# A four-layer graph kernel: the attention layer's first sources start beside the recurrent layer's last tail, and the last chunk's weights are made by ScalarE and out of PSUM

## The chip, the cores and the metric

One core of one Trainium2 chip runs the whole program. The metric is the device time of one execution in microseconds; the kernel before took 1584.54 us, the median of three runs (1582.51 to 1585.18). Engines: PE is TensorE (matrix products), DVE VectorE, ACT ScalarE, POOL GpSimd, SP the engine that issues most DMAs.

## The reference

N = 4096 nodes with 128 features, and a dense stored matrix `adj` of 4096 x 4096. Four layers follow each other, each with a residual and a layer norm over the features:

```
x = norm(x + relu(deg^-1 * A' @ x @ W.T + b))                  # layer 0, averaging
x = norm(x + GRU(relu((adj @ x) @ W_msg.T + b_msg), x))        # layer 1, recurrent
x = norm(x + attention(x, adj))                                # layer 2, 4 heads of 32
x = norm(x + S(adj) @ (x @ W + B))                             # layer 3, distance
```

The attention layer has, for source n and target m, `C = alpha_src[n] + alpha_dst[m]`, `tau = adj[n, m] * exp(max(0.2 C, C))`, divides tau by its sum over the sources, multiplies by adj once more and sums the weighted projections of the sources. The distance layer's S is `exp(-(1/r - 1/mu)^2 / (2 sigma^2))` for 0 < r = adj < 0.5 and 0 elsewhere.

## The kernel before

**Tiling.** 4096 nodes are 8 chunks of 512 (`NCH`, `CH`) and 32 tiles of 128 (`NT`). Targets go by chunk, sources by tile; `adj` comes in blocks of 4 source tiles (1 MB) into a ring of four. Everything is fp32.

**Recurrent layer.** For each chunk PE sums `adj @ x` over 8 blocks (L474), and among the blocks of the next chunk it does the tail of the chunk before: message, gates, residual, transposes, and `l1_attend`, the projection for the attention layer, written to PSUM banks 1 and 2: per node 128 features, 4 source and 4 target logits. ACT takes the exps of the logits into `en` = exp(s), `wn` = exp(-0.8 s) and `vm` (`l1_exp`), DVE multiplies the projections by `en` into `gat` (`l1_attend`). Beside it DVE and ACT make the sensitivities S of the blocks 1, 3, 5 and 7 of each chunk for the distance layer ("kept": cut, seed, refine, sense = square and exp, store to DRAM); they live in `work`, in the places that `tau` (slots 0 to 3) and `tau2` have later, so that slot j of `tau2` may be written only after the store of kept tile j (`kp_out[j]`).

**Attention layer.** For each chunk of targets and each source tile nt (one step): DVE makes four tau tiles, one a head, from the live target row in banks 0 to 3, the source's `wn` and the adj tile (L1496). Where a head is "masked" (head 3 always, head 2 in odd tiles and in the four tiles of `EXTRA`) the tau is taken in a form that needs extra sums. ACT squares the adj tile (`a_sq`, L1053) and the masked tau (L1058, L1061), POOL multiplies the other tau tiles by adj (L437). PE does in this order: denominators (`l2_den`, bank 5), low sums (`l2_low_sums`, bank 7), numerators of the step before (`l2_num`, bank 4). Each has four slots (`NTAU`): DVE waits for the denominators, POOL and ACT for the numerators of four steps ago. A tile of `EXTRA` adds two low sums on PE. The tail of a chunk is spread over the next: `l2_tail_low` at step 2, `l2_combine` at 11, normalise at 15, transposes at 16, `l2_project` at 18, `l2_keep_h` on DVE at 20.

**The hand-over.** PE's stationary operands of the attention layer are small constants: `wd_h`, `wd_m`, `wd_a` (columns for denominators), `wg`, `wg_h`, `neg_h`, `wgx` (weighted projections). DVE makes all of them in `l2_weights`, after the last chunk's `l1_attend`, with about 40 instructions; then it waits for the kept stores and starts step 0. PE waits for `l2_consts` and the first tau. ACT does the last kept tile's square and exp (L883, L887) and its store, then `l1_keep_xt` (L920), the last `l1_exp`, then `l2_live` (L1007), which copies the first chunk's target row to banks 0 to 3. POOL's `l1_keep_x` (L425) adds a bias to the last normalised chunk. Each engine's order is written out by hand, so an instruction waits behind all earlier ones of its engine.

## Time and profile before

| | |
|---|---|
| median of three runs | 1584.54 us |
| profiled execution | 1582.04 us, its span 1579.9 us |
| PE, DVE, ACT, POOL busy | 1509.4, 1403.5, 1048.5, 851.4 us |
| attention layer, PE's first product to its chunk 1 | 598.5 to 686.9 us |
| one later attention chunk | 91.8 us |

The profile comes from one execution, a little faster than the median. Busy time is an average over stages with different limits; a row with a wait says how long the engine stood idle before the instruction and who released it. Matrix products overlap, so the busy time of PE counts the time in which at least one is in flight.

### The profile page before, as it was taken

What the parts mean: (1) busy time and instruction counts of PE and PEld (TensorE: products, weight loads), DVE (VectorE), ACT (ScalarE), POOL (GpSimd) and SP (SyncE); (2) the same over time, 40 slices, a digit from 0 to 9 for tenths busy, and PEclk for the clock granted to TensorE, in tenths of its full rate; (3) what the DMA queues carried; (4) which work ended last, traced back from release to release, by engine and by line L of the source; (5) the groups of instructions that cost most, each with busy time, mean ns of one, the idle gap of its engine ahead of it and who ended that gap; (6) DMA issues with size and microseconds to landing.
All of it is one profiled execution on the core that took longest, in us unless ns stands there. A gap on an engine that the chain in (4) does not pass through costs nothing.

```text
span 1579.9 us, 23684 instructions
## 1 busy us (share of the span) xinstructions
PE 1509.4 (96%) x8582; PEld 604.0 (38%) x8582; DVE 1403.5 (89%) x2039; ACT 1048.5 (66%) x1286; POOL 851.4 (54%) x303
## 2 busy tenths in 40 slices
PE   8999999899999968999999999999999999899997
PEld 3544454344444432333333333333333333444443
DVE  4777678899999979999999999999999999799894
ACT  2344445999999975555656565665656566988883
POOL 2443442011111118999999999999999996000000
PEclk9999999999999988999999999999999999999999
DMA  9878888888888851432332333223233225688871
GB/s 366 337 277 329 316 305 321 313 326 319 319 319 319 321 211 56 124 107 92 108 107 107 107 107 102 89 104 113 102 107 107 81 97 218 262 303 305 308 297 46
DMA packets 48858, 326.11 MB, mean 206 GB/s; under 512 B 5249, under 2 KB 5378, under 8 KB 10626
## 3 DMA queue, kind: packets, MB, share of 16 engines
q1 hardware_dynamic: 42576, 281.23, 49.0%
q10 hardware_dynamic: 6194, 43.61, 7.0%
q8 instruction: 67, 1.10, 0.3%
q14 instruction: 21, 0.17, 0.0%
HBM read 280.71 MB, written 44.11 MB: 206 GB/s over the span
## 4 chain that ended last, share of the span: by engine, by line
PE 68%; DVE 13%; ACT 12%; issue 4%; DMA 2%; POOL 0%; ACTq 0%; DVEq 0%; SPq 0%
PE ps L474 15%; PE ps L710 15%; PE ps L660 11%; PE ps L673 11%; PE ps L753 6%; ACT work L883 3%; DVE work L1569 2%; DVE ring L1568 2%; ACT work L887 2%; PE ps L690 2%; PE ps L661 1%; ACT work L877 1%; DVE work L1369 1%; DMA ring<-in_adjT_dram 1%; PE ps L662 1%
## 5 line engine op out<-in xcount | busy, mean ns | idle before, releaser
L437 POOL TENSOR_TENSOR work<-work,ring 128x1024 f32<-128x1024 f32 (+1 forms) x256 | 708.2, 2818 | 34.7 <-DVE work L1496 32.8
L1496 DVE SCALAR_TENSOR_TENSOR work<-ps,wn,ring 128x512 f32<-128x512 f32 x1024 | 677.6, 746 | 3.0 <-issue 1.9
L710 PE MATMUL ps<-work,gat 128*32 128x512 f32 x1216 | 301.6, 593 | 0.0
L660 PE MATMUL ps<-work,en 128*1 128x512 f32 x1024 | 265.4, 594 | 9.8 <-DVE work L1496 9.8
L673 PE MATMUL ps<-work,gat 128*32 128x512 f32 x512 | 262.5, 594 | 7.3 <-ACT work L1061 7.3
L661 PE MATMUL ps<-work,wd_h 128*2 128x512 f32 x512 | 262.5, 594 | 0.0
L662 PE MATMUL ps<-work,wd_m 128*3 128x512 f32 x512 | 262.5, 594 | 0.0
L690 PE MATMUL ps<-ring,wd_a 128*3 128x512 f32 x512 | 262.3, 594 | 0.0
L710 PE MATMUL ps<-work,wp 128*32 128x512 f32 x512 | 261.3, 592 | 0.0
L474 PE MATMUL ps<-ring,xb 128*128 128x512 f32 x512 | 234.4, 610 | 0.0
L753 PE MATMUL ps<-work,xt 128*128 128x512 f32 x512 | 226.8, 601 | 6.8 <-ACT work L1113 4.4
L474 PE MATMUL ps<-ring,xa 128*128 128x512 f32 x512 | 227.1, 599 | 5.2 <-DMA ring<-in_adjT_dram 5.2
L425 POOL TENSOR_TENSOR xa<-stage,bc 128x512 f32 x8 | 38.9, 4858 | 288.2 <-DVE stage L1230 288.2
L1058 ACT ACTIVATE work<-work 128x512 f32<-128x512 f32 x256 | 158.9, 621 | 36.7 <-DVE work L1496 35.1
L753 PEld LDWEIGHTS ps<-work,xt 128*128 128x128 f32 x512 | 97.2, 193 | 128.6 <-issue 115.6
L474 PEld LDWEIGHTS ps<-ring,xb 128*128 128x128 f32 x512 | 99.0, 197 | 117.2 <-issue 117.2
L1053 ACT ACTIVATE t<-ring 128x512 f32<-128x512 f32 x128 | 80.7, 630 | 94.4 <-PE ps L710 94.4
L474 PEld LDWEIGHTS ps<-ring,xa 128*128 128x128 f32 x512 | 96.3, 192 | 119.8 <-issue 115.2
L677 PE MATMUL ps<-work,attd 128*32 128x512 f32 x256 | 130.9, 593 | 0.0
L710 PE MATMUL ps<-work,t 128*32 128x512 f32 x256 | 130.7, 592 | 0.0
L710 PEld LDWEIGHTS ps<-work,gat 128*32 128x32 f32 x1216 | 67.8, 110 | 120.3 <-issue 112.2
L673 PEld LDWEIGHTS ps<-work,gat 128*32 128x32 f32 x512 | 53.5, 110 | 138.5 <-issue 104.0
(240 smaller groups left out, 2878.8 us busy)
## 6 DMA issues: line engine op xcount, KB each, us to landing
ring<-in_adjT_dram SPq DMA_DIRECT2D x152, 1024.0 KB, 6.9
ring<-in_adj_dram SPq DMA_DIRECT2D x64, 1024.0 KB, 4.9
s_kept<-work ACTq DMA_DIRECT2D x40, 1024.0 KB, 7.3
work<-s_kept SPq DMA_DIRECT2D x40, 1024.0 KB, 5.0
vnext<-v_rows SPq DMA_DIRECT2D x7, 1024.0 KB, 9.7
out_dram<-stage SPq DMA_DIRECT2D x8, 256.0 KB, 5.5
xt<-in_x_T_dram ACTq DMA_DIRECT2D x1, 1536.0 KB, 7.3
xa<-in_x_nat_dram SPq DMA_DIRECT2D x1, 1024.0 KB, 12.4
```

Of the source, the lines that this page charges most:

```text
L437: nc.gpsimd.tensor_tensor(tau2[:, nt % NTAU, 0:k, :], tau[:, nt % NTAU, 0:k, :], a.unsqueeze(1).broadcast_to([P, k, CH]), ALU.mult).then_i ...
L474: last = mm(to, x[:, jt * P:(jt + 1) * P], ring[:, b % RING, t, :], start=(jt == 0), stop=(jt == NT - 1))
L660: mm(bank[5][h * FO:h * FO + 1, :], en[:, nt, h:h + 1], tau[:, slot, h, :], **flags)
L661: mm(bank[5][HALF * FO:HALF * FO + 2, :], wd_h[:, nt, :], tau[:, slot, HALF, :], **flags)
L662: mm(bank[5][MASKED * FO:MASKED * FO + 3, :], wd_m[:, nt, :], tau[:, slot, MASKED, :], start=(nt == 0), stop=False).then_inc(l2_den_read, 1)
L673: mm(bank[7][0:FO, :], g_m, tau2[:, slot, MASKED, :], **flags)
L677: mm(bank[7][2 * FO:3 * FO, :], neg_h[:, nt // 2 * FO:(nt // 2 + 1) * FO], tau2[:, slot, HALF, :], start=False, stop=(nt == NT - 1))
L690: last = mm(bank[5][MASKED * FO:MASKED * FO + 3, :], wd_a[:, nt, :], a, start=False, stop=(nt == NT - 1))
L710: last = mm(bank[4][h * FO:(h + 1) * FO, :], g, tau2[:, slot, h, :], **flags)
L753: last = mm(sum_bank(c), xt[:, jt * P:(jt + 1) * P], inv[:, b, t * CH:(t + 1) * CH], start=(b == order[0] and t == 0), stop=(b == order[-1 ...
L1058: fn(tau2[:, slot, MASKED, :], tau[:, slot, MASKED, :], ACT.Square).then_inc(l2_c_sq, 1)
L1496: v.scalar_tensor_tensor(out=tau[:, nt % NTAU, h, :], in0=bank[h], scalar=wn[:, nt, h:h + 1], in1=a, op1=ALU.mult, op0=ALU.is_lt if h == M ...
```

## The change

The second kernel computes the same. `LATE` = 28 splits the source tiles: 0 to 27 come from chunks 0 to 6 of the recurrent layer, 28 to 31 from the last.

- DVE makes the columns for tiles 0 to 27 (`l2_columns`) after `kept_refine` of the last kept tile, ahead of `l1_argument`; the wide weights for tiles 0 to 27 (`l2_weights`) after `l1_finish`; then it does steps 0 and 1, then the last `l1_attend`, a memset of bank 7, and steps 2 to 31.
- The last `l1_attend` of PE goes to banks 6 and 7. Of the weights for tiles 28 to 31, DVE makes two kinds directly from these banks, ACT two as exps of the logits, and ACT copies the other six after its adj square for source 9. PE waits for them ahead of step 28 (`l2_late`), and for the memset of bank 7 ahead of the first low sums (`l2_ready` 2).
- ACT copies the live target row first, then the transposed x, the kept tile's square, the last exps, the kept tile's exp, and its store.
- The waits for the four kept stores sit at the first four uses of `tau2`, one each. POOL's last `l1_keep_x` comes after its step 0.
- `EXTRA` is (2, 10, 18, 26) instead of (4, 12, 20, 28), and the four tiles' constants are made in one instruction each kind. `l2_keep_h` sits after step 23 instead of 20.

The diff, cut to its core:

```diff
+LATE = NT - TPC
 HALF = 2
 ODD = NT // 2
-EXTRA = (4, 12, 20, 28)
-PLAIN = ((2, NT, 4), (0, NT, 8))
+EXTRA = (2, 10, 18, 26)
+PLAIN = ((0, NT, 4), (6, NT, 8))
...
+        def with_logits(t0, t1, last):
+
+            pair = ps[:, 6:8, 0:2 * (F + 2 * HEADS)] if last else ps[:, 1:3, 0:2 * (F + 2 * HEADS)]
+            return pair.rearrange("p b (t k) -> p b t k", t=2)[:, :, :, t0:t1]
...
+            def l1_keep_x(c):
                 pool.wait_ge(l1_norm, c + 1)
                 nc.gpsimd.tensor_tensor(tiles(xa[:, chunk(c)]), tiles(stage[:, :]),
                                         bc[:, R_B2:R_B2 + F].unsqueeze(1).broadcast_to([P, TPC, F]), ALU.add)\
                     .then_inc(l1_x_kept, 1)

+            with pool.Fori(0, NCH - 1) as c:
+                l1_keep_x(c)
...
-                    if not (first and nt < NTAU):
+                    if first and nt < NTAU:
+                        pool.wait_ge(kp_out[nt], 16 * NCH)
+                    else:
                         pool.wait_ge(l2_mult, c * NT + (nt - NTAU + 1))
                     a = ring[:, nt // TPB % RING, nt % TPB, :]
                     nc.gpsimd.tensor_tensor(tau2[:, nt % NTAU, 0:k, :], tau[:, nt % NTAU, 0:k, :],
                                             a.unsqueeze(1).broadcast_to([P, k, CH]), ALU.mult).then_inc(l2_sq_g, 1)
-
-            for j in range(KEPT):
-                pool.wait_ge(kp_out[j], 16 * NCH)
+                    if first and nt == 0:
+                        l1_keep_x(NCH - 1)
+
...
+                to = (bank[6], bank[7]) if c == NCH - 1 else (bank[1], bank[2])
                 for t in range(TPC):
-                    last = mm(bank[1 + t // 2][:, t % 2 * wide:(t % 2 + 1) * wide],
+                    last = mm(to[t // 2][:, t % 2 * wide:(t % 2 + 1) * wide],
...
+                if not tail and nt == LATE:
+                    pe.wait_ge(l2_late, 1)
...
                     pe.wait_ge(l2_low_taken, c)
+                elif nt == 0:
+                    pe.wait_ge(l2_ready, 2)
...
-            pe.wait_ge(l2_consts, 1)
+            pe.wait_ge(l2_ready, 1)
...
+                if last:
+                    fn(wd_m[:, LATE:NT, 0:1].rearrange("p (b t) k -> p b t k", b=2),
+                       with_logits(F + MASKED, F + MASKED + 1, True), ACT.Exp, scale=0.2).then_inc(l1_exps, 1)
+                    fn(wd_h[:, LATE + 1:NT:2, 0:1], with_logits(F + HALF, F + HALF + 1, True)[:, :, 1, :],
+                       ACT.Exp, scale=0.2).then_inc(l1_exps, 1)
+
+            def l2_late_constants():
+                act.wait_ge(l1_g, NCH)
+                act.wait_ge(l1_exps, 3 * NCH + 2)
+                odd = gat[:, :].rearrange("p (t f) -> p t f", f=P)[:, LATE + 1:NT:2, HALF * FO:(HALF + 1) * FO]
+                fn(wd_h[:, LATE:NT:2, 0:1], en[:, LATE:NT:2, HALF:HALF + 1], ACT.Copy)
+                fn(wd_h[:, LATE + 1:NT:2, 1:2], en[:, LATE + 1:NT:2, HALF:HALF + 1], ACT.Copy, scale=-1.0)
+                fn(wd_m[:, LATE:NT, 1:2], en[:, LATE:NT, MASKED:MASKED + 1], ACT.Copy, scale=-1.0)
+                fn(wd_a[:, LATE:NT, 1:2], en[:, LATE:NT, MASKED:MASKED + 1], ACT.Copy)
+                fn(wd_a[:, LATE + 1:NT:2, 2:3], en[:, LATE + 1:NT:2, HALF:HALF + 1], ACT.Copy)
+                fn(neg_h.rearrange("p (t f) -> p t f", f=FO)[:, LATE // 2:, :], odd, ACT.Copy, scale=-1.0)\
+                    .then_inc(l2_late, 1)
...
-            kept_sense(NCH - 1, 3)
-            kept_store(NCH - 1, 3)
-            l1_keep_xt(NCH - 1)
-            l1_exp(NCH - 1)
...
                 slot = nt % NTAU
+                if first and nt < NTAU:
+                    act.wait_ge(kp_out[nt], 16 * NCH)
...
-            act.wait_ge(l1_g, NCH)
+                    if first and nt == 2 * TPB:
+                        l2_late_constants()
+
+            act.wait_ge(l1_g, NCH - 1)
             l2_live(0, first=True)
-            for j in range(KEPT):
-                act.wait_ge(kp_out[j], 16 * NCH)
+            l1_keep_xt(NCH - 1)
+            kept_square(NCH - 1, 3)
+            l1_exp(NCH - 1)
+            kept_exp(NCH - 1, 3)
+            kept_store(NCH - 1, 3)
...
+                if final:
+                    for b in range(2):
+                        t = LATE + 2 * b
+                        v.tensor_tensor(wg.rearrange("p (t f) -> p t f", f=FO)[:, t:t + 2, :], heads[:, b, :, MASKED, :],
+                                        wd_m[:, t:t + 2, 0:1].broadcast_to([P, 2, FO]), ALU.mult).then_inc(l2_consts, 1)
+                        last = v.tensor_scalar(wg_h[:, t // 2 * FO:(t // 2 + 1) * FO], heads[:, b, 1, HALF, :],
+                                               wd_h[:, t + 1, 0:1], None, ALU.mult)
...
-            l1_chunk(NCH, kept=False)
-            l1_attend(NCH - 1)
...
-                    if tail and nt == 20:
+                    if tail and nt == 23:
...
+            odd = heads[:, 1:LATE:2, HALF * FO:(HALF + 1) * FO]
+            e_m, w_m = en[:, 0:LATE, MASKED:MASKED + 1], wn[:, 0:LATE, MASKED:MASKED + 1]
+            e_h, w_h = en[:, 1:LATE:2, HALF:HALF + 1], wn[:, 1:LATE:2, HALF:HALF + 1]
+            g_m, g_n, g_h = (x.rearrange("p (t f) -> p t f", f=FO) for x in (wg, neg_h, wg_h[:, :]))
...
+            def l2_columns():
...
+                    v.memset(wd_a[:, a:b:d, 2:3], 0.0).then_inc(l2_consts, 1)
...
+                x, d = EXTRA[0], EXTRA[1] - EXTRA[0]
+                e_x, w_x = en[:, x:LATE:d, HALF:HALF + 1], wn[:, x:LATE:d, HALF:HALF + 1]
+                v.tensor_tensor(wd_h[:, x:LATE:d, 0:1], e_x, w_x, ALU.mult).then_inc(l2_consts, 1)
+                v.tensor_scalar(wd_h[:, x:LATE:d, 1:2], e_x, -1.0, None, ALU.mult).then_inc(l2_consts, 1)
+                v.tensor_copy(wd_a[:, x:LATE:d, 2:3], e_x).then_inc(l2_consts, 1)
+                v.tensor_scalar(g_n[:, 0:LATE // 2, :], odd, -1.0, None, ALU.mult).then_inc(l2_consts, 1)
...
+            def l2_weights():
+
+                x, d = EXTRA[0], EXTRA[1] - EXTRA[0]
+                g_x, w_x = heads[:, x:LATE:d, HALF * FO:(HALF + 1) * FO], wn[:, x:LATE:d, HALF:HALF + 1]
+                v.tensor_tensor(g_m[:, 0:LATE, :], heads[:, 0:LATE, MASKED * FO:], w_m.broadcast_to([P, LATE, FO]),
+                                ALU.mult).then_inc(l2_consts, 1)
+                v.tensor_tensor(g_h[:, 0:LATE // 2, :], odd, w_h.broadcast_to([P, LATE // 2, FO]), ALU.mult)\
+                    .then_inc(l2_consts, 1)
+                v.tensor_tensor(wgx[:, 0, :, :], g_x, w_x.broadcast_to([P, len(EXTRA), FO]), ALU.mult)\
+                    .then_inc(l2_consts, 1)
+                v.tensor_scalar(wgx[:, 1, :, :], g_x, -1.0, None, ALU.mult).then_inc(l2_consts, 1)
+                v.memset(bank[5], 0.0).then_inc(l2_ready, 1)
+
+            l1_attend(NCH - 2)
+            kept_refine(NCH - 1, 3)
+            l2_columns()
+            l1_argument(NCH - 1)
+            l1_residual(NCH - 1)
+            l1_variance(NCH - 1)
+            l1_finish(NCH - 1)
+            dve.wait_ge(l2_vnext, HEADS)
+            l2_weights()
+            l2_chunk(0, tail=False, first=True, end=2)
+            l1_attend(NCH - 1, final=True)
             dve.wait_ge(l1_g, NCH)
-            l2_weights()
-            for j in range(KEPT):
-                dve.wait_ge(kp_out[j], 16 * NCH)
-            l2_chunk(0, tail=False, first=True)
+            v.memset(bank[7], 0.0).then_inc(l2_ready, 1)
+            l2_chunk(0, tail=False, first=True, begin=2)
```

## Rows read from the trace of the kernel before

**Rows 1.** Waits, 595 to 1330 us: engine, line, releaser: total us, times, longest.

```profile
ACT t L1053 <- PE ps L710: 94.4, 96, 2.9
DVE xt L1475 <- PE ps L648: 12.4, 7, 1.8
PE ps L660 <- DVE work L1496: 9.8, 1, 9.8
PE ps L673 <- ACT work L1061: 7.3, 8, 1.1
```

**Rows 2.** Busy time by stretch; then PE clock, DMA share, GB/s.

```profile
598.50:602.00 3.50, 3.47 (x20) 0.75 (x24) 3.50 (x6) 2.07 (x4) 3.44 (x2) 0.50 0.00 0
604.70:686.90 82.20, 81.12 (x748) 26.50 (x740) 81.67 (x125) 46.32 (x85) 82.20 (x31) 1.00 0.32 104
686.90:778.70 91.80, 90.91 (x822) 29.79 (x823) 88.64 (x148) 55.17 (x101) 89.60 (x34) 1.00 0.32 104
```

**Rows 3.** Timeline of PE: start, us, line, operation, count, idle time before it.

```profile
583.86 0.66 PE L453 MATMUL ps<-ident,stage 128*128 128x128 f32 x4 [3.21 <-DVE stage L1230]
586.60 2.18 PE L563 MATMUL ps<-wp,xt 128*128 128x136 f32 x8 [2.08 <-ACT xt L920]
598.53 1.02 PE L660 MATMUL ps<-work,en 128*1 128x512 f32 x2 [9.75 <-DVE work L1496]
604.68 0.60 PE L660 MATMUL ps<-work,en 128*1 128x512 f32 x2
```

**Rows 4.** Timeline of ACT across the hand-over.

```profile
581.52 1.99 ACT L883 ACTIVATE work<-work,sc 128x2048 f32<-128x2048 f32 x1
585.95 0.60 ACT L920 ACTIVATE xt<-ps 128x512 f32<-128x512 f32 x1 [0.40 <-ACT work L887]
588.81 0.18 ACT L932 ACTIVATE en<-ps 128x16 f32<-128x16 f32 x1 [2.27 <-PE ps L563]
589.97 2.15 ACT L1007 ACTIVATE ps<-vnext 128x512 f32<-128x512 f32 x4 [0.82 <-DVE gat L1354]
```

**Rows 5.** Timeline of DVE across the hand-over.

```profile
568.58 2.29 DVE L1370 SCALAR_TENSOR_TENSOR work<-work 128x2048 f32<-128x2048 f32 x1
573.01 0.75 DVE L1324 SCALAR_TENSOR_TENSOR pre<-ps,cp,t 128x512 f32<-128x512 f32 x1 [2.14 <-ACT t L910]
...
589.18 0.76 DVE L1354 TENSOR_TENSOR gat<-ps,en 128x256 f32<-128x256 f32 x2 [5.38 <-ACT vm L934]
...
590.73 0.07 DVE L1529 MEMSET wd_a<- 128x8 f32 x2
...
593.22 0.48 DVE L1540 MEMSET ps<- 128x512 f32 x1
593.61 1.21 DVE L1541 TENSOR_TENSOR wp<-gat,wn 128x1024 f32<-128x1024 f32 x1
...
595.66 84.37 DVE L1496 SCALAR_TENSOR_TENSOR work<-ps,wn,ring 128x512 f32<-128x512 f32 x128
```

**Rows 6.** The page's DMA issues: count, KB each, median us to landing.

```profile
s_kept<-work ACTq DMA_DIRECT2D x40, 1024.0 KB, 7.3
```

**Rows 7.** POOL's timeline; last its squares of 595 to 690, ns min/median/max.

```profile
558.16 5.37 POOL L425 TENSOR_TENSOR xa<-stage,bc 128x512 f32 x1 [34.46 <-DVE stage L1230]
583.98 1.28 POOL L425 TENSOR_TENSOR xa<-stage,bc 128x512 f32 x1 [20.45 <-DVE stage L1230]
L437 POOL TENSOR_TENSOR work<-work,ring x33: 2381/2472/3597, 598.6 to 686.8; 128x1024 f32<-128x1024 f32 x20, 128x1536 f32<-128x1536 f32 x13
```

**Rows 8.** Timeline near step 2 of chunk 1: ACT's adj square, PE's low sums.

```profile
692.47 0.62 ACT L1053 ACTIVATE a_sq<-ring 128x512 f32<-128x512 f32 x1
694.19 0.59 PE L673 MATMUL ps<-work,gat 128*32 128x512 f32 x1
```

**Rows 9.** Timeline at the layer's end: DVE's three cuts, POOL's last nine squares.

```profile
1323.77 10.95 DVE L1561 SCALAR_TENSOR_TENSOR ring<-ring 128x2048 f32<-128x2048 f32 x3
1303.70 24.47 POOL L437 TENSOR_TENSOR work<-work,ring 128x1024 f32<-128x1024 f32 x9
```

58 lines of the change are left out of this document (18 added, 40 removed).

## The prediction

> **What bounds the kernel now.** I read the waits of the attention layer (the third) first. In [rows 1] the reader is to see what TensorE (PE) waits for between 595 and 1330 us: 9.8 us once for VectorE's first tau tiles, then 8 waits of about 0.9 us for a ScalarE square, and no other. VectorE waits for PE seven times (12.4 us in all), and ScalarE waits for PE 96 times, 94.4 us. Everybody waits for PE, PE for nearly nobody. Then the busy time by stretch [rows 2]: PE is busy 81.1 of 82.2 us and 90.9 of 91.8 us, at full clock; GpSimd (POOL) 89.6 of 91.8, VectorE 88.6. So from source 2 of chunk 0 on PE sets the pace, POOL is 2 us a chunk behind it, and what starts PE earlier should come through to the end, if PE stays first.
>
> Third, the hand-over itself, engine by engine. PE ends the last projection of the recurrent layer (8 products from 586.60, 2.18 us) at 588.8 and does nothing until 598.53 [rows 3]. It restarts at 1.2 GHz and runs so for 3.5 us [rows 2], so the step of source 2 begins only at 604.68 [rows 3]. What it waits for is a serial stretch: ScalarE exps at 588.81 [rows 4], VectorE's last attend at 589.18, some forty small weight instructions, two memsets, three wide products, and four tau instructions from 595.66 [rows 5]. Ahead of that ScalarE spent 581.52 to 585.5 on the kept tile's square and exp, and so took the transposed x only at 585.95 although PE had it at 584.5 [rows 3, 4].
>
> **The change, part by part.** All times are those of the profiled execution (span 1579.9, whole 1582.04 us; the runs' median of 1584.54 lies 2.5 above that, and I carry the difference of the two kernels over to the median).
>
> 1. *l2_columns on VectorE, between kept_refine and l1_argument.* 18 instructions: in the kernel before, 16 of the same kind run from 589.94 to about 590.80 [rows 5], so 17 small ones cost about 1.0 us, and neg_h over 448 columns 0.45 (three wide ones over 2048 columns take 595.66 - 593.61 = 2.05 us, 1.0 ns a column). Sum 1.4. The refine begins at 568.58 and ends at 570.87; l1_argument starts at 573.01 after 2.14 us of waiting for ScalarE's gate [rows 5]. 570.9 + 1.4 = 572.3: hidden, with 0.7 us to spare. Were that cover gone, each us would move the whole tail. So VectorE's last normalise still ends at 583.8, where PE's transposes begin at 583.86 [rows 3].
>
> 2. *ScalarE.* Its last seed ends at 581.6 (row 581.52 follows it). Now come the four copies of l2_live, 2.15 us [rows 4]: 583.8. Their banks are free, since the last attend now goes to banks 6 and 7. Then x transposed at 584.6 to 585.2, the kept square 2.0 to 587.2, and PE's projection, now from 585.3, to 587.5. Five exps at a pitch of 0.07 to 0.15: 588.1. Kept exp 2.0, store issue 0.33: 590.4. Squares of sources 0 and 1 (a at 0.6, two or three at 0.55 each): 593.3. The store moves 4.9 us later; its landing, 7.3 us at the median [rows 6], is 597.7, and only slot 3 of tau2 needs it, for which POOL comes at 599. Hidden by 1.3 us.
>
> 3. *VectorE after 583.8.* l2_weights: 896 + 448 + 128 + 128 columns at 1.0 ns, 1.6, plus 0.3 for two starts, and one memset of a bank, 0.5 [rows 5]: 586.2. The l2_vnext wait was over at 581.3. Sources 0 and 1, eight tau instructions: 128 of them cover 84.37 us [rows 5], 0.66 each, so 5.3: tau(0) is there at 588.9, tau(1) at 591.5. The final attend: two products 0.76 [rows 5], four small ones 0.6; then its own semaphore 0.1 and the memset of bank 7 0.5: 593.5. The exps (588.1) are there long before. Source 2 starts at 593.5, where before it started at 595.66 + 5.28 = 600.9. VectorE wins 7.4.
>
> 4. *PE.* The denominators of source 0 run at 589.0 (1.7 us at 1.2 GHz). Then comes the added wait for l2_ready 2, since bank 7 holds heads: behind it stand all of PE's work, and so the free slots of everyone. It ends at 593.6. Before, from 598.53 to 604.68 PE did den(0), low(0), den(1), low(1), num(0): 6.15 us, 3.5 at the lower clock. Now den(0) is done, and I take again a restart at 1.2 GHz with 3.5 us in it: low(0) and den(1) 3.5, then low(1) and num(0) 1.7, and 0.2: source 2 begins at 599.0. tau(2) is there at 596.2, num(0) has its POOL square (589.0 + 3.6 = 592.6). **Gain 604.7 - 599.0 = 5.7 us.** The ends: if the gap of 3 us costs no clock, 1.7 more (7.4); if the slow stretch is twice as long, 1.75 less (4.0).
>
> 5. *POOL.* It loses the wait for all stores, starts at 589.0 instead of 598.56, and takes l1_keep_x after its first square. That copy took 1.28 us at 583.98 with VectorE idle, but 5.37 at 558.16 beside 2048-wide VectorE work with both inputs in SBUF [rows 7]. Here it lies beside tau instructions with one input in PSUM; the 1.28 is the nearer row, because POOL's own squares of 1536 columns beside such tau instructions take at most 3.60 us [rows 7], 2.34 ns a column against 2.5 for the 1.28. By 1.28, the squares of sources 0 to 4 end at 592.6, 596.4, 598.8, 601.4, 605.0; PE wants them (num) at 598.1, 601.6, 604.2, 606.7, 610.6. POOL is then 7.4 ahead of its old place and PE only 5.7. By 5.37 the squares come 4.1 later, still before each num, and reach the chunk's end (some 74 us for the other 27) at 683 to 683.5, where PE would want the last at 683: at most 0.5 lost. The Trainium skill (SBUF — State Buffer, Who interferes with whom) says that a VectorE instruction with at most one SBUF input, outside the two-port modes, does not contend with GpSimd; by that rule the copy costs 1.28 and the gain is 5.7, without it 5.2 to 5.7; the rows on POOL's squares agree with it.
>
> 6. *Late weights on ScalarE, after the square for source 9.* Six copies of 4 to 64 columns, 0.1 to 0.25 each, 0.6 to 1.5 us. The masked squares of source 9 stand behind them. ScalarE waits 94.4/96 = 0.98 us for PE before each of 96 of those a-squares [rows 1], and is three slots ahead: hidden; if not, 0.5 once. PE's wait for l2_late comes at source 28, 50 us later: 0.
>
> 7. *EXTRA from 4, 12, 20, 28 to 2, 10, 18, 26.* The same number of PE products. The second square of source 2 falls into the crowded start of each chunk. a_sq(3) starts at 692.47 and ends 693.1; it would be 0.5 later, 693.6, while PE wants it at the low sums of source 2, 694.18 [rows 8]. Slack 0.6 us: 0; if not, under 0.5 a chunk, 3 in all.
>
> 8. *l2_keep_h from source 20 to 23.* It removes VectorE's seven waits of 1.8 us [rows 1]. PE has no wait for VectorE in those chunks, so it brings 0 and makes VectorE lead by more. The 0.9 us of PE for the ScalarE square stay: they follow from taking the numerators.
>
> At the other end of the layer PE's last numerators release the loads of stored tiles, and those start the distance layer's products; all of this moves with PE. VectorE gets to its first cut earlier. In before, that cut from 1323.77 (three in 10.95 us) ran beside POOL's last squares, which kept their pace: nine in 24.47 us [rows 9]. No gain and no loss.
>
> Sum: -5.7, and about 0.1 of small POOL delays at the end of chunk 0 that go: **-5.8 us**, 1576.2 for a profiled execution, 1578.7 as a median.
>
> **Rivals.**
> (a) *PE restarts at full clock or nearly so*, as the gap shrinks from 9.8 to about 3 us. For it: the shorter gap. Against it: the granted clock was already 0.50 in the first 3.5 us after the gap [rows 2], and between 588.8 and 593.6 PE does only den(0). Gain 7.4: 1577.1.
> (b) *The second gate comes later or something behind it does*: the final attend, POOL's copy at 5.37, the store landing, or a ScalarE square at source 2 in each chunk. Each takes 0.5 to 3 off. For it: two of the covers are only 0.6 to 0.7 us. Gain 3.3: 1581.2.
> (c) *The change moves the start and the end does not follow*: POOL, 89.6 of 91.8 busy [rows 2], becomes the pace, or the loads into the distance layer do. Against it: POOL gains more than PE at the start, and nothing in the distance layer is tied to absolute time. 1584.5.
> (d) *Slower: TensorE stays at 1.2 GHz.* Place: chunk 0, from source 0, after work that comes in short pieces (projection, one group of denominators, gate). A step costs at full clock (82.2 - 1.1 of wait)/30 = 2.7 us, extra groups included [rows 1, 2], and as much more at half. From 2.2 further slow steps on the gain is gone; with four, 10.8 us, it is 1589.5. For it: the clock read 0.50 for 3.5 us after the gap. Against it: once fed without a gap it rose for good in those 3.5 us, and here too nothing but PE limits PE after 593.6. The Trainium skill (TensorE: Matmul & The Clock Gate, HAM oscillation) warns of kernels that fall back to the lower clock in every gap; the trace after 604.7 shows 1.00 throughout, with gaps of 0.9 us.
>
> **How the numbers follow.** Forecast 0.60, (a) 0.12, (b) 0.14, (c) 0.08, (d) 0.06. What this kernel's measurement can tell from no change is about 0.2%, 3.2 us: faster means below 1581.4. Forecast and (a) are faster, and three quarters of (b): 0.82. Same: the rest of (b), (c): 0.12. Slower: (d), 0.06. The range, 1575.5 to 1582.5, holds the forecast with the clock's two ends, (a) and (b), and the runs' own spread of 1 to 2 us.
>
> **What would show it.** In the profile after: l1_argument still at about 573.0 (step 1); l2_live at 581.6 and the last exps at 588 (2); tau 0 and 1 before 592, then a break of 2 us, tau 2 from 593.5 (3); PE's first denominators at 589, its low sums at 593.6, and the granted clock 0.50 for 3 us after it; source 2 at 599 (4); POOL's copy 1.3 us (5); no PE wait for ScalarE near source 9 (6) or source 2 (7); VectorE's waits at keep_h gone and chunks still 91.8 us long (8). Attention chunks longer than 91.8, or a source 2 later than 601, would make the prediction wrong.

## The result, and the profile after

The change made the kernel faster by more than was forecast. Its median is 1574.11 us (1573.80 to 1576.22, 4 runs) against 1584.86 us of the kernel before on the same chip; the ratio is 0.9938, 95% interval 0.9924 to 0.9952. Forecast were 1578.7 us and a range down to 1575.5. Run again with 27 runs of before beside it, the two stood at 1574.73 and 1583.42 us, ratio 0.9948 (0.9928 to 0.9967). The profiled execution took 1574.39 us, 7.65 us less than before, where the sum said 5.8; its span is 1572.6 us, 7.3 less. Two executions that took several times as long, 5669 us in `best2` and 9078 us in a run of the kernel before beside it, enter no ratio below.

The hand-over first. Windows of the kernel after, with the columns of [rows 2]: from and to, length, then the busy us (and the number of instructions) of PE, PE's weight loads, VectorE, ScalarE and GpSimd, and at the end TensorE's granted clock, the DMA share and GB/s:

```profile
584.00:589.00 5.00, 3.19 (x14) 2.00 (x16) 4.89 (x11) 4.26 (x8) 0.75 (x1) 0.50 0.00 0
589.00:594.00 5.00, 2.44 (x16) 0.36 (x12) 4.82 (x13) 4.42 (x9) 5.00 (x3) 0.50 0.51 210
594.00:598.00 4.00, 4.00 (x32) 0.98 (x28) 4.00 (x7) 2.36 (x5) 3.69 (x3) 0.71 0.00 0
598.00:602.00 4.00, 4.00 (x44) 1.25 (x40) 4.00 (x7) 1.49 (x3) 3.75 (x2) 1.00 0.00 0
```

TensorE's clock (third column from the end) is at its lower level, 1.2 GHz, until some way into 594 to 598, though the pauses are shorter than before. Timeline of the kernel after over the hand-over, PE, VectorE, ScalarE and GpSimd in turn:

```profile
585.01 2.18 PE L572 MATMUL ps<-wp,xt 128*128 128x136 f32 x8 [0.69 <-ACT xt L933]
588.32 1.02 PE L671 MATMUL ps<-work,en 128*1 128x512 f32 x2 [1.13 <-DVE work L1533]
592.76 1.06 PE L686 MATMUL ps<-work,gat 128*32 128x512 f32 x1 [2.56 <-DVE ps L1601]
597.99 0.60 PE L671 MATMUL ps<-work,en 128*1 128x512 f32 x2
...
572.44 0.75 DVE L1358 SCALAR_TENSOR_TENSOR pre<-ps,cp,t 128x512 f32<-128x512 f32 x1 [1.84 <-PE ps L556]
581.78 1.37 DVE L1264 TENSOR_SCALAR stage<-ps,rs,nm 128x128 f32<-128x128 f32 x4
585.13 0.48 DVE L1587 MEMSET ps<- 128x512 f32 x1
585.52 5.28 DVE L1533 SCALAR_TENSOR_TENSOR work<-ps,wn,ring 128x512 f32<-128x512 f32 x8
590.72 0.75 DVE L1388 TENSOR_TENSOR gat<-ps,en 128x256 f32<-128x256 f32 x2
592.22 0.48 DVE L1601 MEMSET ps<- 128x512 f32 x1 [0.18 <-ACT work L1087]
...
581.10 2.15 ACT L1034 ACTIVATE ps<-vnext 128x512 f32<-128x512 f32 x4
584.36 0.60 ACT L933 ACTIVATE xt<-ps 128x512 f32<-128x512 f32 x1 [1.11 <-PE ps L461]
587.49 0.21 ACT L952 ACTIVATE wd_h<-ps 128x2 f32<-128x2 f32 x1
...
588.25 3.47 POOL L445 TENSOR_TENSOR work<-work,ring 128x1536 f32<-128x1536 f32 x1 [26.31 <-DVE work L1533]
591.65 1.29 POOL L428 TENSOR_TENSOR xa<-stage,bc 128x512 f32<-128x512 f32 x1
```

The single wait of 9.75 us [rows 3] has become two, of 1.13 and 2.56. Step 2 begins at 597.99 instead of 604.68. Waits of the kernel after, 595 to 1324 us (columns as in [rows 1]):

```profile
ACT t L1080 <- PE ps L723: 157.9, 104, 2.9
POOL work L445 <- PE ps L723: 11.8, 7, 2.0
DVE work L1533 <- ACT ps L1034: 9.8, 7, 2.2
PE ps L686 <- ACT work L1090: 7.3, 8, 1.1
```

PE's own eight waits are those of [rows 1], to the tenth. VectorE's 12.4 us at `l2_keep_h` are gone. In their place it waits 9.8 us for ScalarE's copies of the target row, once in each of seven chunks, and now GpSimd too waits for PE. PE's work alone sets the length of these chunks, so none of this shows in it.

The second place is the entry of the distance layer. Before, ScalarE, VectorE, then PE:

```profile
1328.57 0.60 ACT L1017 ACTIVATE agg<-ps 128x512 f32<-128x512 f32 x1 [5.20 <-PE ps L690]
1334.64 0.16 DVE L1431 TENSOR_TENSOR dsum<-vm,ps 128x16 f32<-128x16 f32 x1
1340.49 10.57 PE L753 MATMUL ps<-work,xt 128*128 128x512 f32 x24 [1.87 <-DMA work<-s_kept]
1363.87 15.48 PE L753 MATMUL ps<-work,xt 128*128 128x512 f32 x32 [4.06 <-ACT work L1113]
```

And after:

```profile
1322.10 0.60 ACT L1044 ACTIVATE agg<-ps 128x512 f32<-128x512 f32 x1 [5.20 <-PE ps L703]
1315.04 10.85 DVE L1612 SCALAR_TENSOR_TENSOR ring<-ring 128x2048 f32<-128x2048 f32 x3
1326.52 0.17 DVE L1468 TENSOR_TENSOR dsum<-vm,ps 128x16 f32<-128x16 f32 x1 [0.63 <-PE ps L642]
...
1332.80 10.57 PE L766 MATMUL ps<-work,xt 128*128 128x512 f32 x24 [0.65 <-DMA work<-s_kept]
1356.36 15.70 PE L766 MATMUL ps<-work,xt 128*128 128x512 f32 x32 [4.06 <-ACT work L1147]
```

ScalarE takes the layer's last denominators (the first row of each). VectorE's cuts begin 7.1 us ahead of that instead of 4.8 [rows 9], and its inversion of the denominators comes 4.4 us behind it, waiting for PE, not for the cuts; before it came at 6.1, without a wait, when the cuts were done.

**One ledger for all kernels.** Five marks of the timelines cut the span in six stretches: GpSimd's last copy of x in the recurrent layer's loop, VectorE's last normalise there, PE's step 2 of chunk 0, ScalarE's take of the last denominators, the distance layer's first normalise, the end. The third stretch (to step 2) is the hand-over, the fifth (take to first normalise) the entry of the distance layer. Each is a difference of two start times in one kernel's profiled execution (us; the names of experiments are explained below):

```
kernel        to copy  to norm.  to step 2  to take  to 1st norm.  to end  span
before         558.16     24.27      22.25   723.89         61.90  189.43  1579.9
same_before    556.39     24.21      22.19   723.91         63.77  189.33  1579.8
keeph          557.93     25.22      23.08   723.90         61.77  189.40  1581.3
extra          555.69     24.21      22.01   724.13         63.80  189.36  1579.2
after          556.56     25.22      16.21   724.11         61.07  189.43  1572.6
same_after     555.98     25.21      16.25   724.10         61.06  189.40  1572.0
a_delay        556.33     25.22      22.01   724.11         61.99  189.34  1579.0
a_noearly      556.38     25.22      16.89   724.12         63.74  189.35  1575.7
a_actold       560.10     24.29      14.72   724.11         61.06  189.42  1573.7
a_warm         555.81     25.07      14.44   724.10         62.26  189.42  1571.1
cols_back      558.86     25.15      17.81   724.10         61.78  189.40  1577.1
a_keep20       557.83     24.21      17.07   724.12         65.22  189.45  1577.9
num_gate       560.56     24.30      14.30   724.11         61.81  189.42  1574.5
ng_pool        558.44     26.57      13.04   724.12         63.69  189.44  1575.3
ng_pool2       556.31     25.22      13.04   724.10         61.07  189.46  1569.2
l3warm         559.78     26.42      17.20   724.10         69.01  189.39  1585.9
l3warm2        559.03     25.16      17.14   724.10         60.27  189.40  1575.1
best           557.92     24.20      12.59   724.12         67.70  189.37  1575.9
best2          558.31     24.20      12.60   724.14         60.28  189.37  1568.9
```

The attention layer itself is rigid: 723.9 us with the old EXTRA columns, 724.1 with the new, whatever comes before. All that differs sits at its two ends, and in the stretches ahead of it, which vary by up to 6.3 us, 4.4 of them between `after` and `l3warm`, whose code is the same there. So the 7.65 us are: hand-over 6.04, entry 0.83, EXTRA -0.22, stretches ahead of the normalise 1.60 - 0.95 = 0.65, and 0.35 outside the span (time less span is 2.08 to 2.21 us in every execution of before, 1.74 to 1.87 in every one of after and its variants).

One execution is one draw, and two columns show how far draws of the same code lie apart. To step 2, `after` and `same_after` have 16.2, but `a_keep20`, `l3warm` and `l3warm2`, whose code is the same up to there, 17.07 to 17.20: PE starts each group at the same mark, and only its lower clock lasts some 0.9 us longer. The old hand-over has 22.0 to 22.25 in three kernels and 23.08 in `keeph`. So the hand-over gave 5 to 6 us, and a difference of under 1 us in this column, between single executions, shows nothing by itself.

### The profile page after: what moved, and what is told of

Same layout as the page of the kernel before. It is cut to its first block, busy times and chain, and to the rows that moved or that the text cites. A ratio compares the mean times of both kernels' runs of the same rounds, so it can differ in the third digit from the quotient of the medians.

```text
span 1572.6 us, 23682 instructions
## 1 busy us (share of the span) xinstructions
PE 1507.9 (96%) x8582; PEld 597.3 (38%) x8582; DVE 1404.3 (89%) x2028; ACT 1035.6 (66%) x1294; POOL 851.6 (54%) x303
## 4 chain that ended last, share of the span: by engine, by line
PE 68%; DVE 14%; ACT 12%; issue 4%; DMA 1%; POOL 0%; ACTq 0%; DVEq 0%; SPq 0%
PE ps L723 15%; PE ps L482 15%; PE ps L686 12%; PE ps L671 12%; PE ps L766 5%; ACT work L896 3%; DVE work L1620 2%; DVE ring L1619 2%; ACT work L890 1%; DMA ring<-in_adjT_dram 1%; DVE work L1410 1%; ACT work L900 1%; PE ps L673 1%; DVE work L1411 1%; PE ps L703 1%
## 5 line engine op out<-in xcount | busy, mean ns | idle before, releaser
L723 PE MATMUL ps<-work,gat 128*32 128x512 f32 x1216 | 295.4, 592 | 0.0
L686 PE MATMUL ps<-work,gat 128*32 128x512 f32 x512 | 262.6, 594 | 9.9 <-ACT work L1090 7.3
L482 PE MATMUL ps<-ring,xb 128*128 128x512 f32 x512 | 231.0, 603 | 0.0
L428 POOL TENSOR_TENSOR xa<-stage,bc 128x512 f32 (+1 forms) x8 | 38.9, 4865 | 265.5 <-DVE stage L1264 265.5
```

The lines of the kernel that those rows point to most:

```text
L482: last = mm(to, x[:, jt * P:(jt + 1) * P], ring[:, b % RING, t, :], start=(jt == 0), stop=(jt == NT - 1))
L686: mm(bank[7][0:FO, :], g_m, tau2[:, slot, MASKED, :], **flags)
L723: last = mm(bank[4][h * FO:(h + 1) * FO, :], g, tau2[:, slot, h, :], **flags)
```

## The experiments

**Parts of the change alone, and both kernels again.** `same_before` and `same_after` are the two kernels, unchanged.

> The kernel before, unchanged, timed against itself. Its trace tells how far two executions of one program differ ahead of the hand-over. The profiled pair before/after differs by 7.7 us, the medians by 10.8. Theory A (spread): the recurrent layer's chunks take 38.65 us, some 39.8 for a late adj block, a random number of them a run; then the ratio is 1.000 and this trace shows another number of long chunks than the 2 of 6 seen before. Theory B (the change also moved something in the layers ahead of it): the long chunks belong to this program; this trace shows at least 2 of 6 again and the hand-over (first attention product) at 598 us or later.

> The changed kernel again. Theory A: ratio 0.993 to 0.996 (7 to 10 us), and its trace shows long chunks of the recurrent layer in some executions too. Theory B: again no chunk of 39.8 us, ratio 0.9932 or lower.

```diff
 # keeph: the kernel before
-                    if tail and nt == 20:
+                    if tail and nt == 23:
                         l2_keep_h(c - 1)
 # extra: the kernel before, EXTRA from 4, 12, 20, 28
+EXTRA = (2, 10, 18, 26)
```

> The kernel before with l2_keep_h after step 23 instead of 20, nothing else. My forecast gave it 0: VectorE's seven waits of 1.8 us go, the attention chunks stay 91.76 us. Rival: VectorE ends the layer's last tau tiles earlier against PE, so its three cuts end earlier, l2_invert no longer waits for them (before: 6.1 us from ScalarE's take of the denominators to the invert, after the change 4.4), and the distance layer starts 0.6 to 0.8 us earlier: 0.7 us faster, ratio 0.9996.

> The kernel before with EXTRA at 2, 10, 18, 26, nothing else. Forecast: 0, each attention chunk 91.76 us, PE's step 2 0.86 us longer and step 4 as much shorter. Rival: the second square of source 2 makes PE wait at step 2 of each chunk, up to 0.5 us in each of 7: chunks of 92.3, 3 us slower.

Measured: 1582.55 (ratio 0.9997) and 1574.73 us. Theory A, the spread, holds: GpSimd's copies of x in the recurrent layer follow each other at 38.65 us, and some at 39.7 to 40.0; two of six were long in before, none in same_before, after and same_after, three in l3warm. keeph 1583.41 (0.9995, 0.9986 to 1.0005), extra 1584.62 (1.0003, 0.9991 to 1.0014). Neither part shows in the time alone. The ledger shows what they do: extra costs 0.2 us over eight chunks, and keeph lets VectorE's cuts begin 6.95 instead of 4.80 us ahead of the take. Its entry is at 61.77, no better than the 61.90 of before, but 2 us below the 63.77 and 63.80 of the two others that keep `l2_keep_h` at 20.

**Only the start given back.** `a_delay`: seven additions of 512 columns on VectorE ahead of `l2_weights`.

> The kernel after, with seven additions of 512 columns on VectorE ahead of its late weights (0.70 us and a short wait each, 5.2 us in all; they write a tile that nobody reads). So the hand-over is given back nearly whole: step 2 of chunk 0 comes at 603.2 instead of 597.97 us after the start (604.68 before), and all the rest of the change stays. Theory 1, only the hand-over pays: 1583.4 (before, all runs so far) minus the 1.3 us that are left of it, so about 1582.1 us, and the entry of the distance layer as in before (last denominators to the first normalise 61.8 to 63.8 us). Theory 2, a part of the gain of 8.7 us comes from elsewhere (the distance layer's entry, by VectorE's and GpSimd's lead over TensorE): 1574.7 + 5.2 = 1579.9 us, and that entry stays at 61.1 us.

Measured: 1581.9 us (0.9991, 0.9981 to 1.0001), step 2 back at 22.01, entry 61.99. Theory 1 is right by the time (1582.1) and by the entry, for which it gave 61.8 to 63.8. Of the 8.7 us between before and same_after, 7.2 go when the start goes, more than the 5.8 us of the hand-over; 0.9 of the rest stand in the entry of the profiled executions, and what the others are is not shown.

**The pieces of the hand-over.**

```diff
 # a_noearly: the kernel after
-            l2_chunk(0, tail=False, first=True, end=2)
             l1_attend(NCH - 1, final=True)
 ...
-            l2_chunk(0, tail=False, first=True, begin=2)
+            l2_chunk(0, tail=False, first=True)
 # a_actold: ScalarE's order
-            l1_keep_xt(NCH - 1)
             kept_square(NCH - 1, 3)
-            l1_exp(NCH - 1)
             kept_exp(NCH - 1, 3)
             kept_store(NCH - 1, 3)
+            l1_keep_xt(NCH - 1)
+            l1_exp(NCH - 1)
 # cols_back
-            l2_columns()
             l1_argument(NCH - 1)
 ...
             l1_finish(NCH - 1)
+            l2_columns()
```

> The kernel after, without the two steps of tau ahead of the last attend on VectorE: late weights, last attend, memset of bank 7, then sources 0 to 31 in a row. Theory 1, TensorE's second gate and its cold clock set step 2: the gate opens 5.3 us earlier, tau(0) comes at about 590 us and tau(1) at 592.6; TensorE then has den, low, den, low, num in a row, 3.5 us of them at half clock, from 590.0; step 2 waits for tau(2) at 595.2, so it comes at 596 to 597 us, 1 to 2 us earlier than in after: 1573 to 1574 us. Theory 2, VectorE's early steps are worth what they cost: step 2 comes 0.5 to 1 us later than in after, as den(1) waits for tau(1): 1575.5 us.

> The kernel after, with the kept tile's square, exp and store put back ahead of the transposed x and the exps on ScalarE (the banks' copies stay first). Theory 1, the order on ScalarE hardly matters once VectorE has sources 0 and 1 to do: the exps come 4.3 us later, at about 592, so the last attend ends at 593.5 instead of 592.2 and step 2 comes 1 to 1.5 us later: 1576 us. Theory 2, the order on ScalarE carries most of the gain: step 2 comes 3 to 4 us later, 1578 us or more.

> The kernel after, with the 18 small weight instructions (1.4 us) put back behind VectorE's last normalise. Theory 1, ahead of the argument they are hidden by a wait: here they delay all that VectorE does behind the normalise, so step 3 begins 20.2 instead of 18.8 us behind the normalise, and the time is 1576.1 us. Theory 2, they are not hidden there but cost the argument 0.5 us or more (the stretch before the normalise would get shorter here): 1575.5 us or less.

`a_noearly`: 1576.7 us (0.9954). Step 2 comes at 16.89, not 1 to 2 us earlier: theory 1 is out. That it comes 0.7 later than in after, as theory 2 has it, is no more than draws of one code differ by; clearer is that PE starts the low sums of source 0 at 12.30 us behind the normalise, where after has 10.98. `cols_back`: 1578.07 us (0.9961), step 2 1.6 later than in after, and the same low sums at 12.31, 1.33 later, while the stretch ahead of the normalise stays (25.15 against 25.22): the small instructions are hidden ahead of the argument. `a_actold` missed both theories: 1574.79 us (0.994), no slower, and step 2 comes 1.5 us *earlier*, at 14.72. PE and its clock in a_actold:

```profile
590.88 2.18 PE L572 MATMUL ps<-wp,xt 128*128 128x136 f32 x8 [4.41 <-ACT xt L933]
592.99 1.02 PE L671 MATMUL ps<-work,en 128*1 128x512 f32 x2
595.65 0.62 PE L686 MATMUL ps<-work,gat 128*32 128x512 f32 x1 [1.13 <-ACT work L1087]
...
591.00:594.00 3.00, 3.00 (x16) 1.84 (x16) 2.81 (x6) 0.91 (x7) 3.00 (x1) 0.50 0.74 303
594.00:598.00 4.00, 2.87 (x31) 0.74 (x28) 3.82 (x11) 4.00 (x9) 3.91 (x3) 1.00 0.00 0
```

The projection comes 3.3 us later behind the normalise (6.49 against 3.23), but from it on PE has one pause, of 1.13 us, spends its slow stretch on projection and denominators, and is at full clock, 2.4 GHz, where the low sums start. In after the early projection is followed by two pauses, and the low sums are slow. That called for a test of the clock by itself.

**The clock.** `a_warm` fills the two pauses of the kernel after with products nobody reads (idle products):

```diff
             pe.wait_ge(l2_ready, 1)      # ahead of it: one of them
 ...
+                    for i in range(3):
+                        mm(bank[4], ident[:, :], xt[:, chunk(0)], start=True, stop=True)
                     pe.wait_ge(l2_ready, 2)
```

> The kernel after, with four idle products on TensorE (128x512 by the identity, into the free bank 4; 0.87 us each at the lower clock): one ahead of the first denominators, three between them and the second gate. They fill the two pauses of 1.1 and 2.6 us. All stretches are counted from the start of VectorE's last normalise; in after step 3 of chunk 0 begins 18.8 us behind it. Theory 1, the clock is what the hand-over still pays for, as TensorE falls back in pauses: the granted clock is 1.00 from the second gate on, and step 3 begins 1.5 to 1.8 us earlier, at 17.2 us: 1573.0 us. Theory 2, VectorE's next tau tiles set these steps anyway: the clock is up but step 3 does not move: 1574.7 us.

```profile
584.00:589.00 5.00, 4.90 (x19) 2.48 (x19) 4.89 (x9) 4.29 (x8) 1.66 (x1) 0.59 0.00 0
589.00:594.00 5.00, 4.92 (x29) 1.62 (x30) 4.82 (x13) 4.75 (x9) 5.00 (x3) 1.00 0.51 210
```

Same windows as above: 1.00 instead of 0.50 from 589 on, and step 2 at 14.44 instead of 16.21 us behind the normalise, 1.77 less (and 2.6 to 2.8 less than the 17.07 to 17.20 of the other draws); step 3 comes at 17.0 instead of 18.8, as theory 1 has it. The expectation's price of an idle product belongs to the full clock: the one ahead of the denominators took 1.92 us at the lower clock, the three behind them 2.84 together at the full one. The span is 1571.1, the shortest but for two kernels below; the median, 1575.03 us (0.9946, 0.9931 to 0.9962), does not show it: its six runs lie between 1571.7 and 1579.0 us. So the clock's part is shown within the hand-over, and a gain in time is not shown.

**The entry.** `a_keep20` is the kernel after with `nt == 20` again:

> The kernel after, with l2_keep_h back at source 20. Theory 1, VectorE's lead at the layer's end pays in the entry of the distance layer: VectorE waits 1.8 us in each chunk again, the inversion comes 6.0 instead of 4.4 us after the last denominators are taken, the block of 32 products ahead of the first normalise starts at 35.3 or more instead of 34.25 us after that point, and the first normalise comes 0.8 to 2.7 us later: 1576 us. Theory 2, as predicted before the result, it brings nothing: entry at 61.1 us and 1574.7 us.

```profile
1319.29 10.95 DVE L1612 SCALAR_TENSOR_TENSOR ring<-ring 128x2048 f32<-128x2048 f32 x3
1330.16 0.16 DVE L1468 TENSOR_TENSOR dsum<-vm,ps 128x16 f32<-128x16 f32 x1
...
1335.31 12.27 PE L766 MATMUL ps<-work,xt 128*128 128x512 f32 x24 [3.58 <-DMA work<-s_kept]
1360.39 16.95 PE L766 MATMUL ps<-work,xt 128*128 128x512 f32 x32 [4.06 <-ACT work L1147]
```

1579.32 us (0.9964, 0.995 to 0.9978): by the ratios 2.5 to 4 us slower than after, and the entry grows by 4.15. Theory 1 is right that the lead pays, but the rows give it only a part of these 4.15. The cuts begin 3.9 instead of 7.1 us ahead of the take (1323.23), so the inversion waits for them and comes at 6.9. PE's block of 24 records (a product of this form shows as two) then starts 1.4 us later against the take and takes 12.27 instead of 10.57; the block of 32 records starts at 37.2 instead of 34.3 and takes 16.95 instead of 15.70. The two longer durations, 1.7 and 1.25 us, are TensorE's clock, and they come without the change of `l2_keep_h` too. This is `a_noearly`, which has it at 23:

```profile
1358.34 16.91 PE L766 MATMUL ps<-work,xt 128*128 128x512 f32 x32 [4.06 <-ACT work L1147]
```

Its block of 24 took 12.26, and its entry is 63.74; `ng_pool` is the same within 0.1 us. What goes with `l2_keep_h` in all kernels is this. At 23 the cuts begin 7.0 to 7.1 us ahead of the take, the inversion comes at 4.4, the block of 24 at 10.6 to 10.8, and the block of 32 at 34.25 to 34.28 (35.7 in the two kernels just named). At 20 (before, same_before, extra, a_keep20) the cuts begin 3.9 to 4.8 ahead, the inversion comes at 6.0 to 6.9, the block of 24 at 11.9 to 12.1 (10.6 in same_before), and the block of 32 at 35.3 to 37.2. The entry without idle products in it is 61.06 to 63.74 with 23, median 61.8 of eleven executions, and 61.90 to 65.22 with 20, median 63.8 of four. So the lead is worth some 2 us, an estimate from few executions, and the clock's draws as much again. The block of 24 waits for the load of a stored tile; how VectorE's lead reaches that load is not shown.

> The kernel after, with eight idle products (128x512 by the identity, into bank 6, which is free by then) on TensorE in the pause of 4.06 us ahead of the last block of chunk 0 of the distance layer. In after that pause is followed by 32 products in 15.7 us, where 32 at full clock take 13.8 (8 in 3.6 less the end's latency, 0.43 each). Theory 1, the spread of the entry is TensorE's clock: the 32 products take 13.9 us, the first normalise comes 59.2 to 59.4 us after the last denominators instead of 61.1, and the time is 1572.9 us or a little less, as the dearer cases of the entry go too. Theory 2, the block is held by its operands, not by the clock: entry at 61 us and 1574.7 us.

> The kernel after, with four idle products (0.87 us each at full clock, 3.5 us) in the pause of 4.06 us that TensorE makes ahead of the last two blocks of chunk 0 of the distance layer, one block earlier than in the try before. Theory 1, what varies in the entry is TensorE's clock behind that pause: the 32 products take 13.9 us instead of 15.7 to 17.0, the first normalise comes 59.2 to 59.4 us after the last denominators instead of 61.1 or more, and the time is 1572.9 us or a little less. Theory 2, the block is held by its operands: entry at 61 us, 1574.7 us or, if the idle products run over the pause's end, up to 0.9 us more.

```diff
 # l3warm, and best: the entry, TensorE
                 if i == NBLK - 1:
                     pe.wait_ge(l2_h, NCH)
+                    for k in range(8):
+                        mm(bank[6], ident[:, :], xt[:, chunk(0)], start=True, stop=True)
 # l3warm2, and best2
-                if i == NBLK - 1:
+                if i == NBLK - 2:
                     pe.wait_ge(l2_h, NCH)
+                    for k in range(4):
+                        mm(bank[6], ident[:, :], xt[:, chunk(0)], start=True, stop=True)
```

```profile
1368.07 7.03 PE L775 MATMUL ps<-xt,ident 128*128 128x512 f32 x16
```

`l3warm` (1583.39 us, 0.9991) was misplaced: its eight products, this row, lay behind the pause and took 7.03 us; the entry grew by 7.9. PE's work there is on the path, nearly one to one. `l3warm2` puts four in the pause:

```profile
1355.47 3.60 PE L775 MATMUL ps<-xt,ident 128*128 128x512 f32 x8
1359.69 7.13 PE L766 MATMUL ps<-work,xt 128*128 128x512 f32 x16 [0.63 <-ACT work L1149]
1367.46 7.13 PE L766 MATMUL ps<-work,xt 128*128 128x512 f32 x16 [0.63 <-ACT work L1149]
```

Each half of the block runs at full clock (7.13 us for 16 records), but waits for ScalarE: the entry is 60.27, 0.8 less than in after. Both theories hold in part: from after's 61.1 to 60.3 it was the clock, and there ScalarE's chain becomes the bound. `best2` has the same 60.28. The time, 1575.2 us (0.9942), is that of after.

**A faster kernel.** `num_gate` writes the last attend's heads to banks 4 and 6, zeroes bank 7 early and lets PE wait only ahead of the numerators of source 0. `ng_pool` moves the four wide weight instructions to GpSimd; `ng_pool2` starts them behind VectorE's last normalise; `best` and `best2` add to it the idle products of l3warm and l3warm2.

```diff
-                elif nt == 0:
-                    pe.wait_ge(l2_ready, 2)      # ahead of the low sums
+                elif nt == 0:
+                    pe.wait_ge(l1_g, NCH)        # ahead of the numerators
+                    pe.wait_ge(l2_wg, 4)         # ng_pool, ng_pool2
 # GpSimd, ahead of its first square
+                pool.wait_ge(l1_pre, NCH)        # ng_pool2: l1_norm, NCH
+                pool.wait_ge(l2_vnext, HEADS)
+                mul(g_m[:, 0:LATE, :], heads[:, 0:LATE, MASKED * FO:], w_m..., ALU.mult)
```

> The kernel after, with the last attend written to banks 4 and 6, so that bank 7 is zeroed with bank 5 and TensorE's second gate moves from the low sums of source 0 to its numerators; the kept tile's square, exp and store on ScalarE come after the square of source 1. Theory 1, the gate with nothing ahead of it but one group of denominators costs 3 us: TensorE does den, low, den, low of sources 0 and 1 before the gate, mostly at half clock, and step 2 comes at 594.8 instead of 597.97 us: 1571.5 us. Theory 2, TensorE's half clock sets the time whatever the gate: it restarts at 588 and has its slow stretch there, but waits for the last attend at 593 again and falls back; then step 2 comes at 597 us or later and the time stays at 1574 to 1575 us.

> The kernel with the gate at the numerators (1573.3 us), with the four wide weight instructions moved from VectorE to GpSimd, which is idle there (with the copy of x ahead of its first square). In that kernel VectorE's own work from its normalise to tau(2) now sets step 2 (tau(2) 13.3 us, step 2 14.3 us, step 3 16.9 us after the start of the normalise). Theory 1, VectorE's chain is the bound: 2.2 us less on it, step 3 at 14.7 us, 1571.1 us. Theory 2, TensorE's slow stretch or GpSimd's slower weights (2.5 ns a column, 4 us) set it: step 3 at 16 us or later, 1573 us.

> The kernel with GpSimd's weights and the gate at the numerators, but GpSimd starts its four weight instructions only when VectorE's last normalise is done (and copies x behind its first square again). Theory 1, GpSimd's instruction with both inputs in SBUF held VectorE's 4-column instructions up: those are 0.16 us again, the stretch from the last copy in the loop of the recurrent layer to the last normalise is 24.2 to 25.2 us instead of 26.57, step 3 stays at 15.6 us behind the normalise, and the time is 1571.5 us. Theory 2, the stretched instructions had another cause: they stay at 0.9 to 1.5 us, and the time at 1573 us or more; or the weights, 1.3 us later, now hold TensorE's first numerators: step 3 at 17 us.

> Both: GpSimd's late weights with the gate at the numerators, and the eight idle products in the distance layer's entry. Theory 1, the two gains add: step 3 at 15.6 us behind the normalise (after: 18.8) and entry at 59.3 us (after: 61.1), so 5.0 us less than after: 1569.7 us. Theory 2, what the start wins is lost on the way or in the entry: 1571.5 us or more.

> The kernel with GpSimd's late weights behind the normalise and the gate at the numerators (1571.0 us), with the same four idle products in the pause of the distance layer's entry. Theory 1: entry at 59.3 instead of 61.1 us, 1569.2 us. Theory 2: no change, 1571.0 us.

Medians and ratios: num_gate 1573.3 (0.9929), ng_pool 1576.15 (0.9946), ng_pool2 1571.01 (0.9915, 0.9903 to 0.9928, five runs within 1570.62 and 1571.97), best 1579.55 (0.997), best2 1570.77 us (0.9915). num_gate reached 1.9 of the 3.2 us expected of it at step 2: VectorE's own chain to tau(2) had become the bound, as ng_pool then showed (1.3 us less to step 2). ng_pool lost it again ahead of the normalise, and its median lies above num_gate's. GpSimd and VectorE there:

```profile
581.68 1.74 POOL L459 TENSOR_TENSOR wp<-gat,wn 128x896 f32<-128x896 f32 x1 [17.87 <-ACT vnext L934]
583.38 0.96 POOL L460 TENSOR_TENSOR t<-gat,wn 128x448 f32<-128x448 f32 x1
...
581.89 1.54 DVE L1275 TENSOR_TENSOR n<-y 128x4 f32<-128x4 f32 x1 [0.97 <-ACT y L847]
583.47 0.89 DVE L1276 SCALAR_TENSOR_TENSOR n<-n,ve 128x4 f32<-128x4 f32 x1
```

VectorE's instructions of four columns end when GpSimd's do: 581.89 + 1.54 = 583.43 beside 581.68 + 1.74 = 583.42, and 584.36 beside 584.34. From the wait's end to the normalise it is 3.12 us. In ng_pool2 it is 0.79:

```profile
580.74 0.16 DVE L1276 TENSOR_TENSOR n<-y 128x4 f32<-128x4 f32 x1 [0.97 <-ACT y L848]
580.94 0.16 DVE L1277 SCALAR_TENSOR_TENSOR n<-n,ve 128x4 f32<-128x4 f32 x1
```

That is 2.33 us, of which the column to the normalise shows only 1.35, as PE had its slower case there in ng_pool2 (25.22) and not in ng_pool. Theory 1 is right about the instructions, and its time was met (1571.0 against 1571.5). The rest of the 6.1 us between the two spans, 2.1 to the copy and 2.6 in the entry, is tied by no row to GpSimd's place, so the time may have met its forecast partly by luck. The Trainium skill (SBUF — State Buffer, Who interferes with whom) says that a VectorE instruction with two SBUF inputs contends with a GpSimd instruction that reads SBUF and that the later one waits the other out; these rows agree. best2 has the shortest span, 1568.9 us, but is not told apart from ng_pool2 in time. best, forecast at 1569.7 us, missed: its eight idle products lie where l3warm's do, and its entry is 67.70.

## Why the prediction was wrong

The forecast was 1578.7 us and the median 1574.1: 4.6 us less, and below the range. By the ledger these are 2.8 of the carry to the median (9 below), 0.83 of the distance layer's entry (8), 0.65 of the stretches ahead of the normalise and 0.35 outside the span, for which the sum had no term, and 0.34 more of the hand-over (4), less 0.22 for EXTRA (7) and the 0.1 of small POOL delays, which no run shows. The chain of the hand-over was right. Two steps failed: the carry, which is the largest term, and "No gain and no loss" at the layer's other end, which is the one with a wrong mechanism.

1. *l2_columns hidden.* Right: 1.4 us, and behind them the argument still waits 1.84 us, now for PE; cols_back confirms it.
2. *ScalarE.* Right: the exps are done 5.9 us behind the start of the normalise, forecast were 588.1 - 582.4 = 5.7.
3. *VectorE.* Right: tau(0) and tau(1) in 5.28 us, final memset ending 10.9 us behind the normalise (forecast 11.1).
4. *PE.* The mechanism and the slow restart were right: step 2 at 16.21 us behind the normalise, where the forecast was 599.0 - 582.4 = 16.6. The gain is 6.04 instead of 5.7 in this pair; the later draws of 17.07 to 17.20 lie on the other side of the forecast. The slow stretch, which the step took as given, can be avoided: with the pauses filled (a_warm) step 2 comes 1.77 us earlier. Rival (a), a restart at full clock, did not happen, nor did (b) to (d): no second gate came later, the end followed the start, and the clock rose for good.
5. *POOL.* Right: the copy took 1.29 us.
6. *Late weights.* Right: PE has no new wait for ScalarE.
7. *EXTRA at 0.* Off by 0.2 us in all, inside its bounds.
8. *l2_keep_h at 0, and "No gain and no loss" at the layer's other end.* This step failed. It saw that VectorE would get to its first cut earlier and gave that nothing. It brings nothing to chunks that PE bounds, but at the layer's end VectorE has three cuts to do ahead of the inversion, and in before they, not PE, make the inversion late (6.1 us behind the take instead of 4.4). The entry is 0.83 us shorter in the pair of profiled executions, and some 2 us by the medians of all kernels with `l2_keep_h` at 23 and at 20. The other part of the entry's size, TensorE's clock in two blocks behind pauses, stood in no term either. By itself this step would not have brought the time out of the range.
9. *The carry to the median.* This failed too, and it is the larger error. The forecast took the gain of the profiled execution (forecast 5.8, by the rows 7.65) from a median that lies 2.5 us above its own profile, while after's median lies 0.3 below its own. These 2.8 us are the rest of 10.4. Part is likely the entry, where before's profiled execution had one of the better values (61.90) and two later ones of the same order did not (63.8); the later medians of before, 1583.41 to 1584.72, put part of it down to three runs being few. That split is argued, not shown. With more runs the difference of the medians is 8.7 us. The ledger's parts reach that only with the entry's dearer case: 5.94 + 2.71 - 0.19 + 0.35 = 8.81 in same_before against same_after, 7.0 with the 0.83 of the first pair. So some 1.7 of the first 10.4 us were the luck of few runs.

Not settled: why the stretches ahead of the normalise differ so between kernels that are alike there (the number of long copies is one part, and the last part goes with PE's clock, 0.50 or 1.00 between 566 and 569 us, worth 1.0 us), what the 0.35 us outside the span are, and why the lower clock lasts 0.9 us longer in some executions of one code. Why keeph alone gains nothing in the median while a_keep20 loses 2.5 to 4 us stays open too; keeph's profiled execution had both slower cases at the start (25.22 and 23.08), which hide 1.8 us.

## What to carry to other kernels

Ask of every engine off the critical path what it has to do in the next stage before that stage's first dependent step; a lead that is worth nothing in a steady loop can be worth something there (here some 2 us for cuts that start 2 to 3 us earlier). Split a span by a few marks and compare stretch by stretch before comparing totals: here one rigid stretch of 724 us made effects of 0.2 us visible that medians of eleven runs could not show. But look at several executions before reading a difference under the spread of one code, here 1 us at the hand-over. And where the tensor engine restarts, late and with one short pause beat early with two, by 1.5 us or more to step 2.

## What the runs showed of the hardware

- With pauses of 1.13 and 2.56 us the granted clock stayed at 0.50 (1.2 GHz) through 589 to 594 us; with idle products in them it was 1.00. The Trainium skill (TensorE: Matmul & The Clock Gate, HAM oscillation) describes kernels that pay the restart again after each wait; this trace agrees at the entry, where a pause of 4.06 us at full clock is followed by a granted clock of 0.50 and by 32 records in 15.48 to 16.95 us instead of some 13.9 (0.43 each, as in `l3warm2`, where the clock read 1.00 throughout the entry). At the hand-over the clock had not risen before the pauses.
- A 128x4 VectorE instruction with its inputs in SBUF took 1.54 us beside a GpSimd instruction of 1.74, and 0.16 without it; tau instructions with one input in PSUM kept their 0.66 us beside GpSimd's copy and squares.
- GpSimd's product of 896 columns took 1.74 us, 1.9 ns a column, VectorE's 1.08.
